# Semaphores cleared within the next stage, last experts loaded beside the linear attention, read-back in the last experts' block, one-hot parts stored apart

**Profile.** How to read it: one execution, slowest core, us unless ns; L and a number is a source line. 1 busy time by engine, 2 the same in 40 slices (tenths; PEclk the granted TensorE clock), 3 DMA queues, 4 the chain that set the end, 5 groups by cost and what they waited for, 6 DMA issues and landing times. The chain is left out here.

```text
span 1006.3 us, 21765 instructions
## 1 busy us (share of the span) xinstructions
PE 759.4 (75%) x7877; PEld 582.0 (58%) x7877; DVE 624.5 (62%) x1440; ACT 415.7 (41%) x801; POOL 462.9 (46%) x576
## 2 busy tenths in 40 slices
PE   1256899999999999997537998673988872677753
PEld 1123566767667777775436887532766651666652
DVE  1556467777766666663798887563566656656634
ACT  0145255555555444443304665302766650322321
POOL 0035302222237767767067777003655543677740
PEclk9988599999999999998657999766999995899995
DMA  6900000000000000000001113206000000111115
GB/s 179 304 0 1 1 1 2 2 2 2 2 2 2 13 12 12 18 13 27 1 0 48 51 52 50 11 3 186 8 17 18 17 28 5 38 45 43 43 23 167
DMA packets 35965, 36.47 MB, mean 36 GB/s; under 512 B 4515, under 2 KB 28056, under 8 KB 35876
## 3 DMA queue, kind: packets, MB, share of 16 engines
q1 hardware_dynamic: 30756, 25.29, 8.4%
q0 software_dynamic: 5120, 9.98, 4.8%
HBM read 26.86 MB, written 8.91 MB: 36 GB/s over the span
## 5 line engine op out<-in xcount | busy, mean ns | idle before, releaser
L796 DVE TENSOR_REDUCE attend_negmax<-ps 128x4 f32<-128x1024 f32 (+1 forms) x128 | 139.8, 1092 | 100.5 <-PE ps L536 99.6
L719 ACT ACTIVATE attend_prob<-ps 128x1024 f32<-128x1024 f32 (+1 forms) x128 | 110.5, 864 | 161.8 <-PE ps L553 161.6
L536 PE MATMUL ps<-attend_key,attend_query 32*128 32x256 f32 (+2 forms) x1024 | 130.5, 372 | 10.9 <-DVE attend_negmax L796 9.8
L553 PE MATMUL ps<-attend_query,attend_key 32*128 32x256 f32 (+2 forms) x1024 | 128.0, 345 | 0.0
L536 PEld LDWEIGHTS ps<-attend_key,attend_query 32*128 32x128 f32 x1024 | 82.5, 191 | 53.6 <-issue 48.6
L545 PE MATMUL ps<-attend_maxT,pick 32*128 32x256 f32 (+2 forms) x512 | 100.6, 389 | 0.5 <-ACT attend_prob L719 0.5
L1603 POOL DMA_INDIRECT sums_xs<-table,sums_source x80 | 78.9, 986 | 27.9 <-issue 20.4
L1349 PE MATMUL ps<-sums_xT,sums_own 128*128 128x128 f32 x640 | 86.4, 282 | 0.1
L1349 PEld LDWEIGHTS ps<-sums_xT,sums_own 128*128 128x128 f32 x640 | 80.0, 196 | 1.0 <-issue 0.3
L553 PEld LDWEIGHTS ps<-attend_query,attend_key 32*128 32x128 f32 x1024 | 78.2, 186 | 0.4
L473 POOL TENSOR_SCALAR attend_rstd<-attend_spread 128x2 f32<-128x2 f32 x32 | 7.3, 229 | 148.7 <-DVE attend_spread L846 148.7
(11 more groups left out here) (359 smaller groups left out, 1797.3 us busy)
## 6 DMA issues: line engine op xcount, KB each, us to landing
w<-in_L_ffn_w SPq DMA_DIRECT2D x1, 4096.0 KB, 31.1
table<-rows SPq DMA_DIRECT2D x32, 128.0 KB, 1.8
x<-in_x SPq DMA_DIRECT2D x4, 512.0 KB, 9.0
experts<-in_L_ffn_W SPq DMA_DIRECT2D x1, 2048.0 KB, 9.0
experts<-in_L_ffn_W SPq DMA_DIRECT2D x4, 512.0 KB, 10.0
rows<-outputs SPq DMA_DIRECT2D x8, 256.0 KB, 5.3
out<-last_result SPq DMA_DIRECT2D x8, 256.0 KB, 2.3
sums_xs<-table,sums_source POOLq DMA_INDIRECT x80, 2.6
```

What stands on the lines that cost most here:

```text
L536: return nc.tensor.matmul(ps[:, SCORE + i, at:at + width], query[rows, n % 3, a * 128:(a + 1) * 128], key[rows, n % 3, odd, from_:from_ + ...
L553: return nc.tensor.matmul(ps[:, KEY_SCORE + i, at:at + width], key[rows, n % 3, odd, b * 128:(b + 1) * 128], query[rows, n % 3, from_:from ...
L719: nc.scalar.activation(of_pair(t // 4, t % 4)[:, :, 0:wide], ps[:, KEY_SCORE:KEY_SCORE + 2, 0:wide], ACT.Exp).then_inc(prob_ready, 1)
L796: last = nc.vector.tensor_reduce(out=negmax[:, s // 4 % 2, :, r:r + 2, odd].rearrange("p a r -> p r a"), in_=ps[:, SCORE:SCORE + 2, 0:2 * ...
```

**Timings so far.**

| | us |
|---|---|
| three runs | 1005.67, 1007.22, 1010.37 |
| median | 1007.22 |
| profiled execution | 1008.03 |
| its span on the engines | 1006.3 |

**Reference program.**

```python
x = x + _L0_conv_ref(_gn(x), ...)        # group norm, channel gate, spatial gate
x = _L1_conv_ref(x, ...)                 # full attention over the 256 tokens of an image, 8 heads of 16
t = _to_tokens(x)
t = t + _L2_attn_ref(_ln_t(t), ...)      # causal attention in a sliding window of 64 tokens
t = t + _L2_ffn_ref(_ln_t(t), ...)       # 16 experts, 2 of them per token: see below
t = t + _L3_attn_ref(_ln_t(t), ...)      # causal linear attention
t = t + _L3_ffn_ref(_ln_t(t), ...)       # 8 experts, 1 of them per token: see below
x = _from_tokens(t, x)
```

```python
top_vals, top_idx = jax.lax.top_k(gate_logits, TOP_K)
routing_w = jax.nn.softmax(top_vals, axis=-1)
h = jax.nn.silu(jnp.einsum('td,efd->tef', x, w1))
h_mean = jnp.einsum('te,tef->ef', mask, h) / jnp.maximum(counts, 1)[:, None]
y_mean = jnp.einsum('ef,edf->ed', h_mean, w2)
out = jnp.einsum('tk,tkd->td', routing_w, y_mean[top_idx])
```

```python
probs = jax.nn.softmax(xt @ Ws + bs, axis=-1)
routes, prob_max = jnp.argmax(probs, axis=-1), jnp.max(probs, axis=-1)
h = jax.nn.gelu(xt @ w1 + bb1, approximate=False); y = h @ w2 + bb2   # of each expert
out = jnp.einsum('te,etd->td', one_hot(routes), y) * prob_max[:, None]
```

**Modification.** Four edits.

**Clears.** `stage()` no longer adds a block. A new object `signals` keeps the semaphores of the stage that has just ended, and POOL clears them at some place in the next stage's block: in `attend` behind its four fills and ahead of the addition of a bias to the tokens, in `expert_sums` and `expert_outputs` behind `cast_constants`, in `mix_means` as POOL's only work, in `attend_linear` behind three fills and ahead of the first root. The last stage's are not cleared.

```diff
+class Signals:
+    def __init__(self):
+        self.held = ExitStack()
+        self.used = []
+    def retire(self, held, used):
+        self.held.close()
+        self.held, self.used = held, used
+    def clear(self, pool):
+        for s in self.used:
+            pool.sem_clear(s)
...
         yield sb, sem
-        with nc.Block() as block:
-            @block.gpsimd
-            def _(pool):
-                for s in taken:
-                    pool.sem_clear(s)
+    signals.retire(held, used)
```

```diff
         with nc.Block() as block:
             @block.sync
             def _(sp):
+                load_experts(sp)
                 for n in range(IMAGES):
                     sp.wait_ge(rows_ready, n + 1)
                     sp.dma_start(table[1 + N * n:1 + N * (n + 1), :].rearrange("(a p) c -> p a c", p=128),
```

```diff
-    numbers = room_too[:, 0:2 * tile_rows].rearrange("p (i t a n) -> p i t a n", i=2, t=CHUNK, a=2)
+    numbers = room_too[:, 0:2 * tile_rows].rearrange("p (i a t n) -> p i a t n", i=2, a=2, t=CHUNK)
...
-            pool.wait_ge(tile_hot_ready, q + 1)
-            nc.gpsimd.tensor_tensor(numbers[:, q % 2, :, 1, :], tile_hot[:, q % 2],
-                                    over(number16[:, at:at + CHUNK, None], [128, CHUNK, tiles]), ALU.mult)\
-                .then_inc(tile_numbers, 1)
+            act.wait_ge(tile_hot_ready, q + 1)
+            for j in range(CHUNK):
+                last = nc.scalar.activation(numbers[:, q % 2, 1, j, :], tile_hot[:, q % 2, j, :], ACT.Copy,
+                                            scale=float(at + j))
+            last.then_inc(tile_numbers, 1)
...
-            nc.vector.tensor_scalar(numbers[:, q % 2, :, 0, :], tile_hot[:, q % 2], consts["next"][:, 0:1], None,
+            nc.vector.tensor_scalar(numbers[:, q % 2, 0], tile_hot[:, q % 2], consts["next"][:, 0:1], None,
```

```diff
-                for r in range(BODY):
-                    pool.wait_ge(stored[r], 16 * S3 // BODY)
+            @block.sync
+            def _(sp):
+                for r in range(BODY):
+                    sp.wait_ge(stored[r], 16 * S3 // BODY)
+                for g in range(8):
+                    sp.dma_start(gathered[:, 4 * g:4 * g + 4, :],
+                                 outputs[512 * g:512 * g + 512, :].rearrange("(a p) c -> p a c", p=128))\
+                        .then_inc(read_back[g], 16)
...
+                for g in range(8):
+                    act.wait_ge(last_turned, g + 1)
+                    if g >= 4:
+                        act.wait_ge(written[g - 4], 16)
+                    nc.scalar.activation(result[:, g % 4, :], ps[:, LAST + g % 2, :], ACT.Copy).then_inc(taken, 1)
...
                 for g in range(8):
-                    at = slice(4 * g, 4 * g + 4)
-                    dve.wait_ge(arrived[g], 16)
-                    nc.vector.tensor_tensor(gathered[:, at, :], gathered[:, at, :],
-                                            weight[:, at, None].to_broadcast([128, 4, C]), ALU.mult).then_inc(scaled, 1)
-                    dve.wait_ge(scaled, g + 1)
-                    nc.vector.tensor_tensor(tokens[:, at, :], tokens[:, at, :], gathered[:, at, :],
-                                            ALU.add).then_inc(added, 1)
+                    dve.wait_ge(read_back[g], 16)
+                    for t in range(4 * g, 4 * g + 4):
+                        last = nc.vector.scalar_tensor_tensor(out=tokens[:, t, :], in0=gathered[:, t, :],
+                                                              scalar=weight[:, t:t + 1], in1=tokens[:, t, :],
+                                                              op0=ALU.mult, op1=ALU.add)
+                    last.then_inc(added, 1)
```

More of the change, by code:

```diff
@@ L36 @@
 S2, S3 = slot_tiles(E2, K2), slot_tiles(E3, K3)
+class Signals:
[8 more added lines that the diff above has]
+            pool.sem_clear(s)
+signals = Signals()
 @contextmanager
 def stage(nc, name):
-    taken = []
+    held, used = ExitStack(), []
     with ExitStack() as ctx:
@@ L225, in _ @@
             def _(pool):
+                signals.clear(pool)
                 for m in range(IMAGES // 2):
@@ L876, in _, with attend_linear @@
                             take_logits(n - 6)
-def attend_linear(nc, xf, tokens, rows, table, w, consts, parity, o_bias, gate, logits, ps):
+def attend_linear(nc, xf, tokens, rows, table, load_experts, w, consts, parity, o_bias, gate, logits, ps):
     ident = consts["ident"]
@@ L1597, in _ @@
                 cast_constants(pool)
-                number_tiles(pool)
+                signals.clear(pool)
                 pool.wait_ge(source_ready, 1)
@@ L1715, in mix_means, with _ @@
         with nc.Block() as block:
+            @block.gpsimd
+            def _(pool):
+                signals.clear(pool)
             @block.tensor
@@ L1881, in _ @@
                 down(S3 - 1, BODY - 1)
+                for g in range(8):
+                    pe.wait_ge(added, g + 1)
+                    if g >= 2:
+                        pe.wait_ge(taken, g - 1)
+                    for a in range(4):
+                        mm = nc.tensor.transpose(ps[:, LAST + g % 2, a * 128:(a + 1) * 128], tokens[:, 4 * g + a, :],
+                                                 consts["ident"][:])
+                    mm.then_inc(last_turned, 1)
             @block.scalar
```

87 lines of the change are left out of this document (31 added, 56 removed).

**Effect.** The kernel now needs 4.6% less time.

| | before | after |
|---|---|---|
| median of four runs (before: the three above and one more), us | 1007.84 | 960.83 |
| lowest, highest | 1005.67, 1010.37 | 959.56, 963.85 |
| profiled execution's span | 1006.3 | 959.9 |
| ratio, with its 95% interval | | 0.9537 [0.9504, 0.957] |

The kernel is 47 us faster. The forecast was 960.3 in a range from 953.5 to 968.0. Whether its steps were right is a second question, since errors can cancel, and here some did. So the two profiles are laid side by side, stage by stage, from the release of a barrier or the first instruction behind it.

A forecast was written before the change was run, and what follows sets the result against it. Stages run one after another between barriers, so savings on the path count in full: 14.6 + 13.2 + 6.8 + 8.2 + 2.1 + 2.0 = 46.9 off 1008.03 gives 961.1; median 0.8 lower, 960.3, range 953.5 to 968.

The forecast's parts named there:

- Clears: Between stages: removing 194 clears at 0.0805 us saves 15.6 us, less 1.05 for 13 in the linear attention: 14.6.
- Load: Ahead of the linear attention: the block for the experts' transfers goes, hidden by that stage, gaining 13.2 us.
- Drain: Before the read-back: SP waits for the scattered writes, POOL may drain beside the read-back, gaining 6.8 us.
- Rival 2: At the read-back: it is held by what POOL's drain waited for, 6.8 us stay, 967.1; chance 0.05.
- Ordering: Sums and last experts: without POOL's product DVE sets the pace, 18.8 and 7.8 us, gaining 8.2 and 2.1.
- Rival 1: Ordering and end: small operations on ACT and DVE pay their fixed part in full, losing 5.8 us, 966.1; chance 0.12.
- End: Last eight groups: four fused products replace two wide ones, PE sets the pace at 1.12 us a group, gaining 2.0.

The follow-up runs named there:

- the end apart: The changed kernel, with the read-back and all behind it in a block of its own after POOL's wait for the scattered writes: 965.54 us, ratio 0.9574.
- the repeat: The changed kernel measured and profiled once more, with no edit: 959.26 us, ratio 0.9511.

**Why the prediction held.**

**Clears.** Right. 143 clears put back cost 10.7 to 12.3 us by the medians, 10.5 by the price of 0.0805 less the 1.05 of the linear attention. The one gap in the cover was as forecast: the 13 clears ahead of the first root delayed it by 0.9 us, and moved to the end they leave the stage 0.7 to 0.9 us shorter. No row shows anyone waiting for the clears of the other stages.

**Load.** Right. The block took 12.9 to 13.2 us wherever it stood, and the transfers may lie at the start of the linear attention or 45 us later.

**Drain.** Right by the rows, 6.8 forecast, 6.9 with the end apart; the medians show 4.7 and 6.3. That the drain starts behind the wait was taken from one pair of rows, and held. Rival 2 falls: in the changed kernel the read-back is issued at 944.35, 0.07 us behind SP's wait, while the drain runs on to 949.8.

**Ordering.** Right in the sum, 8.2 and 2.1 forecast, 8.2 and 27.03 - 18.85 = 8.18 measured in the sums; in the last experts' stage 9.90 - 7.90 = 2.0 (814.83 to 822.73). The terms were off in opposite directions. DVE's product was put at 0.4 us, from what it lasted after POOL had ended; it lasts 0.55, of which 0.09 lie under the next instruction, so a chunk took 4.07 for 4.0. ACT's copies were put 0.18 apart; they stand (2.65 - 0.25) / 15 = 0.16 apart, so ACT ended earlier. The pace was set by DVE, as forecast. But the reading of the 2.61 us as waiting for POOL was the step that mattered; it was read off the 0.34 us between two ends, and the kernel with POOL's product back showed it.

**Rival 1**, small operations paying in full, fell. Its rule of the Trainium skill (VectorE: DVE Perf Modes, section "The TRN2 errata — SBUF-src ops pay a fixed extra latency per instruction") makes it an estimated 253 and 220 ns for a copy of 80 and of 40 elements. The trace agrees with these as durations, 253 and 220 to 222, closer than the 280 and 248 that I drew from other rows. As a distance between starts they do not hold here: 0.16 and (2.12 - 0.22) / 15 = 0.13. For DVE's fused products the rival came close, 0.27 for its 0.281, see the end.

**End.** The sum was right, 2.0 against 2.2, by other terms and with luck. The fused products stand 0.27 apart, not 0.2: the eight products of the earlier trace rows that served as measure have one input tile, these have two; whether that is the reason wasn't tried. So DVE still set the pace with 1.08 us a group, TensorE waiting for each, and not TensorE, which I had put at 1.12. And the forecast took the lower level for the whole end, at which the kernel with the end apart gains 17.7 - 16.8 = 0.9; the 2.2 belong to a profile in which the granted clock was 0.72. Over the ten profiles with this form and four buffers the end takes 15.3 to 16.8 us. ACT's wait for a store was there (1.1 to 1.2 us in both profiles); what it costs stays open.

**What was missed.** The forecast let every other stage keep its length. Three did not in the first profile: `attend` -1.9, the linear attention -2.8 beyond its clears, `mix_means` +2.0. All three go with the granted clock. Over all profiles `attend` has 380.3 to 380.8 us where the clock is 0.60 to 0.62 in its first 30 us, and 382.4 to 382.6, once 383.9, where it is 0.51 to 0.53, whatever the kernel changes. `mix_means` has 32.0 and 32.3 us from release to release behind a block of clears, with 0.54 and 0.53 in its first 29 us; without that block it has 30.0 to 30.3 with 0.65, or 31.0 to 31.6 with 0.59. So some of the 2.0 there, 0.4 at the least, does come with the change, and the forecast had no term for it. It let a better clock at the start of a stage only shorten the time, some 3 us of its lower end, and gave no price to a worse one. That these three rows, -2.7 together, nearly cancelled the rows which came out better (2.2 together, 0.7 of it in the sums) is luck, and so is the agreement of 960.83 with 960.3 to half a microsecond.

**What to carry to other kernels.**

Where a kernel clears up between its stages while all engines stand at a barrier, price one step from the gap between a release and the next instruction, and move the steps under an engine that waits; look there for what stands right behind them on that engine. Where two engines work side by side and one of them ends a constant moment after the other, ask whether its duration is its own, and move the other one's work: the layout that looked at fault cost nothing. A wait that ends a block also lets a drain begin; give the wait to an engine that has nothing to drain. And compare the lengths of a stage only between profiles with the same granted clock in it.

**What the runs showed of the hardware that was not expected.**

A stage may begin at the upper clock and lose it just as its work starts: TensorE's granted clock was 0.87 in the first 5 us of the linear attention with 0.74 us of work, then 0.50 and 0.61 with 4.81 and 5.00. The kernel before, which stood idle for 14 us ahead of the same work, began at 0.50 and was at 0.78 and 1.00 in the second and third window. That held up this execution by 2.0 us. It is not the price of the earlier start: the repeat and five other profiles with the same start were back at 0.99 to 1.00 from 8.5 us on and lost nothing there.

POOL's drain behind scattered writes was 6.58 us in the kernel before and 6.59 with the end apart, though the wait for all those writes had just ended. In the eleven other profiles, where no wait stands between, it ended 6.6 us behind the end of the last scatter. So it took the same whether the writes had landed when it began or not.
